# The identity is added to the base matrices by accumulating transfers instead of by VectorE

## What was changed

The first tile keeps VectorE's addition. For every later tile GpSimd waits for the load of the base matrix, and asks for a transfer of the 128x128 identity (64 KB, 512 bytes per partition) from memory that is added to the block in w_in. VectorE waits for that transfer in place of the load. GpSimd's requests stand up to four tiles ahead, in its queue before the store of the tile.

```diff
+        w_summed = sems("w_summed", W_RING)
...
+            def add_ident(q):
+                o, slot = tiles1[q][1], q % W_RING
+                pool.wait_ge(w_loaded[slot], 16 * (q // W_RING + 1))
+                pool.dma_start(w_in[:, slot, o * P:(o + 1) * P], ident, accum_op=ALU.add).then_inc(w_summed[slot], 16)
+
             pool.dma_start(idx_sb[:, :], idx).then_inc(idx_in, 16)
             pool.wait_ge(idx_in, 16)
+            for q in range(1, 5):
+                add_ident(q)
             for q, (s, o, h) in enumerate(tiles1):
+                if q and q + 4 < len(tiles1):
+                    add_ident(q + 4)
                 pool.wait_ge(x1_made, q + 1)
                 pool.dma_start(x1_d[s, o, h, :, :], x1_out[:, q % X1_RING, :]).then_inc(x1_stored[q % X1_RING], 16)
...
             def form_matrix(m):
                 s, o, b = chunks[m]
                 q, slot = m // 2, m // 2 % W_RING
-                if m % 2 == 0:
-                    dve.wait_ge(w_loaded[slot], 16 * (q // W_RING + 1))
-                    tile = w_in[:, slot, o * P:(o + 1) * P]
+                if m == 0:
+                    dve.wait_ge(w_loaded[0], 16)
+                    tile = w_in[:, 0, 0:P]
                     add(tile, tile, ident_sb[:, :]).then_inc(w_ident, 1)
-                    dve.wait_ge(w_ident, q + 1)
+                    dve.wait_ge(w_ident, 1)
+                elif m % 2 == 0:
+                    dve.wait_ge(w_summed[slot], 16 * ((q - 1) // W_RING + 1 if slot else q // W_RING))
                 dve.wait_ge(sign_ready, m + 1)
                 add(m_raw[:, m % M_RING, :], m_raw[:, m % M_RING, :], w_in[:, slot, :]).then_inc(m_ready, 1)
```

## What the kernel has to compute

```python
output = jnp.einsum('bsi,oi->bso', hidden_states, W) + b
sign = (2 * mask - 1).astype(hidden_states.dtype)
diff = jnp.einsum('bsi,bio->bso', hidden_states, sign)
x = x + output + diff * coeff[:, None, None]
...
act = jax.nn.silu(gate) * up          # gate, up: x @ W.T + adapters
x = x + down                          # down: act @ W_down.T + adapters
```

## Baseline

| | before |
|---|---|
| time, median of 3 | 1568.48 us (1566.87 to 1569.62) |
| profiled execution: its time, its span | 1568.5 us, 1566.8 us |
| TensorE busy | 1540.5 us (98%) |
| VectorE busy | 1219.6 us (78%) |
| ScalarE busy | 800.9 us (51%) |
| GpSimd busy | 427.3 us (27%) |
| identity additions, from 20 to 195 us | 30, median 284 ns |
| m_lo on VectorE, 40 to 220 us | 55, mean 1218 ns |
| GpSimd store of a tile (L720), 40 to 220 us | mean 542 ns |
| DMA from 20 to 195 us | 363 GB/s mean |

### Profiler output for the unedited kernel

How to read it: one execution, slowest core, us unless ns; L and a number is a source line. 1 busy time by engine, 2 the same in 40 slices (tenths; PEclk the granted TensorE clock), 3 DMA queues, 4 the chain that set the end, 5 groups by cost and what they waited for, 6 DMA issues and landing times. The chain is left out here.

```text
span 1566.8 us, 23444 instructions
## 1 busy us (share of the span) xinstructions
PE 1540.5 (98%) x7550; PEld 1300.0 (83%) x7550; DVE 1219.6 (78%) x2136; ACT 800.9 (51%) x1478; POOL 427.3 (27%) x824
## 2 busy tenths in 40 slices
PE   6999999999999999999999999999999999999999
PEld 6999987888888888878888877888888888778887
DVE  7999988777666767688888887667676666798886
ACT  8999856444444444443334464444444444433332
POOL 0000133333333333253410043333322223443200
PEclk9999999999999999999999999999999999999999
DMA  9999854444444444799593625444444446996653
GB/s 365 371 370 360 334 191 131 159 155 134 152 144 139 158 159 158 237 333 317 167 375 109 245 84 164 158 158 131 154 140 155 139 140 199 319 374 215 218 189 115
DMA packets 141961, 325.66 MB, mean 208 GB/s; under 512 B 22416, under 2 KB 50320, under 8 KB 141840
## 3 DMA queue, kind: packets, MB, share of 16 engines
q0 software_dynamic: 61216, 176.21, 33.6%
q1 hardware_dynamic: 76016, 139.57, 26.2%
q10 hardware_dynamic: 4608, 8.39, 1.4%
HBM read 233.51 MB, written 90.18 MB: 207 GB/s over the span
## 5 line engine op out<-in xcount | busy, mean ns | idle before, releaser
L1528 PE MATMUL ps<-op_b,hi 128*128 128x512 f32 x1616 | 499.3, 390 | 6.0 <-ACT p5c L795 3.1
L1144 DVE TENSOR_TENSOR lo<-raw,hi 128x512 fp32r<-128x512 f32 (+2 forms) x640 | 333.1, 530 | 125.2 <-ACT hi L795 123.2
L795 ACT ACTIVATE hi<-raw 128x512 fp32r<-128x512 f32 (+1 forms) x592 | 304.9, 519 | 228.1 <-PE ps L1528 182.2
L1528 PEld LDWEIGHTS ps<-op_b,hi 128*128 128x128 f32 x1616 | 303.0, 188 | 71.4 <-ACT p5c L795 4.0
L1528 PE MATMUL ps<-op_b,lo 128*128 128x512 f32 x808 | 316.0, 391 | 0.0
L1528 PE MATMUL ps<-op_d,hi 128*128 128x512 f32 x800 | 248.6, 392 | 3.8 <-DVE acc L1147 3.3
L1524 PE MATMUL ps<-op_b,hi 128*128 128x512 f32 x816 | 251.8, 390 | 0.0
L645 POOL DMA_DIRECT2D operand_scratch<-ot x140 | 75.1, 537 | 535.2 <-DVE ot L1144 511.2
L1147 DVE TENSOR_TENSOR acc<-acc,ps 128x512 f32<-128x512 f32 x248 | 169.8, 685 | 50.8 <-PE ps L1528 43.6
L1528 PEld LDWEIGHTS ps<-op_d,hi 128*128 128x128 f32 x800 | 147.7, 188 | 39.4 <-DVE acc L1147 9.1
L1524 PEld LDWEIGHTS ps<-op_b,hi 128*128 128x128 f32 x816 | 153.3, 188 | 30.7
(11 more groups left out here) (131 smaller groups left out, 2315.1 us busy)
## 6 DMA issues: line engine op xcount, KB each, us to landing
operand_scratch<-ot POOLq DMA_DIRECT2D x140, 512.0 KB, 3.8
op_d<-operand_scratch POOLq DMA_DIRECT2D x140, 512.0 KB, 11.0
raw<-in_wgu SPq DMA_DIRECT2D x168, 256.0 KB, 3.6
m_raw<-in_mask SPq DMA_DIRECT2D x64, 512.0 KB, 6.3
raw<-in_wd SPq DMA_DIRECT2D x160, 128.0 KB, 4.8
w_in<-in_w SPq DMA_DIRECT2D x32, 512.0 KB, 7.1
x_scratch<-x_out POOLq DMA_DIRECT2D x32, 256.0 KB, 5.3
acc<-x_scratch POOLq DMA_DIRECT2D x16, 512.0 KB, 7.5
```

Of the source, the lines that this page charges most:

```text
L795: return nc.scalar.activation(o, i, ACT.Copy)
L1144: return nc.vector.tensor_tensor(o, a, b, ALU.subtract)
L1528: return mm(dst, weight, v, start=False, stop=stop, skip_group_check=True)
```

## Forecast, written ahead of the run

TensorE was taken to set the pace of the mask stage. A loss of 0.4 us per tile, about 9 us over 24 tiles, less 3 and 0.5, gave 5.5 us slower: 1574 us, range 1566.5 to 1586.

## On the chip

The kernel now needs 1.6% more time.

| | before | after |
|---|---|---|
| time, median | 1568.97 us (1566.87 to 1569.62, 4 runs) | 1592.51 us (1590.92 to 1596.98, 4 runs) |
| ratio to before, 95% interval | | 1.0158 (1.0146 to 1.0170) |
| span of the profiled execution | 1566.8 us | 1590.8 us |
| last sum of the mask stage starts at | 189.9 us | 214.8 us |
| VectorE's waits for the adding transfer | | 37.7 us, 19 times |

The last sum starts 24.9 us later and the span is 24.0 us longer, so the loss is made in the mask stage. These windows of the kernel after have the columns of the earlier trace rows: length, busy us and instructions of PE, PEld, DVE, ACT, POOL, granted clock, DMA share, GB/s.

A forecast was written before the change was run, and what follows sets the result against it.

The forecast's parts named there:

- VectorE's relief wins nothing where TensorE is full: Mask stage: removing VectorE's 0.28 us addition per tile, about 9 us, shortens nothing at full TensorE; at most 1.1 us credited.
- The credit of 0.5 us: Mask stage: the 0.5 us subtracted from the forecast loss; VectorE's relief was credited with at most 1.1 us.
- The way round the slots: Reuse of w_in's three slots: 2.6 + 7.1 + 0.5 + 4.5 + 3.6 = 18.3 us, against TensorE's 17.1 us per three tiles.
- the term of the adding transfer: Between load and sums: GpSimd's issue about 0.5 us, then 4.5 us estimated for 64 KB to land.
- The other terms of the way round: Slot reuse: 2.6 us from last sum to load issue, 7.1 us to landing, 3.6 us for two sums and m_lo.
- The tiles without an x residual hold TensorE's pace: Later tiles of the mask stage: a shorter slot cycle about holds TensorE's pace; loss counted only over 24 earlier tiles.
- VectorE's lead of 3 us hides a part: Mask stage: VectorE's estimated 3 us lead over TensorE hides that much of the about 9 us loss.
- The rival in which the transfer lands in under 3 us: Mask stage: slot cycle closes within 17 us, 1.1 us returns, 1567.4 us, no change; chance of same 0.32.

## Looking back

### Why the prediction was right in its mechanism and too small in its size

The prediction was 1574 us, in a range of 1566.5 to 1586; the kernel takes 1592.51 us, outside it. The direction was right, and so was the mechanism (a second transfer behind each load, with only three slots to hide it); the size was off by a factor of four.

- **The main cause.** A 64 KB transfer that lands only 6.1 us after its issue now stands between the load of each base matrix and the sum that reads it, and only three slots hold base matrices. With the same 31 transfers made into a tile that nobody reads the kernel took 1567.67 us against 1567.49 before; with a fourth slot for the first 20 tiles it took 1580.73 us, and TensorE did 210 or 211 matmuls per 25 us from 50 to 150 us, where the changed kernel did 170 to 201. So it is the chain, and not the traffic.
- **"VectorE's relief wins nothing where TensorE is full": right.** With the identity left out altogether the kernel took 1566.70 us, a ratio of 0.9998 (0.9988 to 1.0008). The credit of 0.5 us in the sum lies within that uncertainty.
- **The way round the slots (last sum, load, adding transfer, sums), predicted as 18.3 us: the term of the adding transfer was too small.** Issue and landing were put at 0.5 + 4.5 = 5.0 us, from a 128 KB load of the same queue that took 5.0 us in the kernel before. Measured, they are 6.1 us in one number, since the time to landing includes the issue. Of the 1.1 us between, the addition is 0.6: with plain transfers in place of the adding ones they landed after 5.5 us. The rest goes with the queue being slower under the new transfers: with them made into a tile that nobody reads, the same 128 KB load took 5.5 us, too.
- **The other terms of the way round came out about right.** Over the last 27 tiles the timeline of the changed kernel gives, in the mean, 2.2 us from the last sum to the load's issue (predicted 2.6), 7.3 to GpSimd's request (7.1), 6.3 to the first sum (5.0) and 3.7 for the two sums (3.6), in all 19.4 us against 18.3. TensorE needs 17.1 us for three tiles, so the excess over it nearly doubled, and the loss per tile was 0.73 us, not 0.4.
- **"The tiles without an x residual hold TensorE's pace": wrong.** From 175 to 200 us, where some of them are, the changed kernel did 177 matmuls, against 211 before. In the last five tiles the load is issued 1.5 us after the last sum instead of 2.6, but the two sums take 4.1 us instead of 3.5, since another operation of VectorE stands between them, and the way round is 19.3 us. So the slots cost time in all 28 tiles from the fifth to the last, 21.9 us; the prediction had 9 us in 24 tiles.
- **The start of the stage had no term.** The second tile's sums waited 4.27 us for the first adding transfer and began 3.4 us late; at the fourth tile, before any wait for a slot used again, the sums were 3.0 us late.
- **"VectorE's lead of 3 us hides a part": true only inside the stage.** The last sum is 24.9 us late and TensorE's last matmul of the stage 21.8 us (202.0 and 223.8 us), so 3.1 us were hidden there. But the next layer's start lost 2.2 us again, and the kernel is 24.0 us longer: in the end 0.9 us were hidden. In the sum, 5.5 us predicted and 12.9 more for the slots, 3.0 for the start, 2.1 for the lead and 0.5 for the credit make the 24.0 us.
- **The rival in which the transfer lands in under 3 us** did not come about: the shortest of the landings was 2.5 us, but the median 6.1.

The Trainium skill, on the page "DMA: Bandwidth & Descriptors", section "Anatomy of one DMA — SWDGE (gpsimd) path", fits the time of a transfer asked for by GpSimd as about 2.0 us plus its bytes at 436 GB/s; an estimate by that page for 64 KB is 2.15 us. The traces here disagree, with 6.1 us adding and 5.5 us plain while the DMA engines are busy for a share of 0.93 to 1.03, and the measurement decides.

TensorE's clock is a rival for a part of the loss. In the changed kernel TensorE was granted half its clock in stretches, 0.95 in the mean from 25 to 200 us, where before it had 1.00. With the same transfers into a tile that nobody reads it was back at 1.00 from 25 us on, so the lower clock came with the waits. A slower TensorE could make the sums late only through an engine that waits for it, and of those that form the matrices ScalarE alone did so for more than 0.5 us (the changed kernel from 0 to 230 us: us in total, times, longest):

```profile
ACT x_out L838 <- PE ps L1540: 3.6, 6, 1.4
```

So the clock explains at most about 4 of the 24.9 us by which the last sum is late. What stays open is its share in the 2.2 us lost behind the stage, where TensorE was granted 0.77 from 262 to 268 us.

### What to carry to other kernels

Before moving a step from an engine to a transfer, walk the way round the buffer that it is put into: last read, issue, load, new transfer, first read. If that is longer than the number of slots times the pace of the stage, the difference is paid in every tile. Here one more slot stopped it, where a transfer that landed 0.6 us sooner took off a fifth to a quarter of the loss. Take a small transfer's time from what that queue's transfers take under the traffic of that very stage, do not scale it down with its bytes, and leave room for what the new traffic adds (the queue's 128 KB load went from 5.0 to 5.5 us). Where the two sides are as close as 18.3 and 17.1 us, an error of 1.1 us in one term nearly doubles the loss, so the range has to be wide upwards. And price the start of the stage apart: there the latency is exposed once, whatever slack the steady state has.

### What the hardware showed beyond this

- **DMA engines with a share of 1.00 had room.** From 50 to 75 us the kernel before moved 378 GB/s at a share of 0.99; the kernel that made the added transfers into a tile that nobody reads moved 388 at 1.05, and lost no time. The busy share alone did not say whether more traffic would hurt. What did grow was the stores' time to landing, from 5.1 to 7.0 us.
- **Time to landing hardly followed size.** In the changed kernel 64 KB took 6.1 us, 256 KB 6.5 and 512 KB (another queue) 7.0.
- **An adding request costs GpSimd more.** 0.85 us against 0.54 for the plain one of the same size.
- **TensorE's clock fell behind a wait.** Windows of the kernel after: length, busy us of PE and its matmuls, granted clock, DMA share, GB/s:

```profile
120.00:122.00 2.00, 2.00 (x19) 1.00 0.96 365
122.00:124.00 2.00, 1.10 (x10) 1.00 0.95 348
124.00:126.00 2.00, 0.06 (x1) 0.83 1.02 397
126.00:128.00 2.00, 2.00 (x9) 0.50 1.04 352
```

TensorE was idle for 2.8 of the 4 us from 122 to 126 us, and then ran at half clock (1.2 GHz), 9 matmuls in 2 us instead of 19, until about 132 us. Its busy share there is 100%, so a full PE row alone doesn't show that TensorE is at its pace: count the matmuls, or read the clock beside them.
